# Language-model layer on one core: three score banks, one shared bank for side products, and row sums that travel by transfers

## The chip, the cores and the metric

The kernel runs on 1 core of one Trainium2 chip. The metric is the device time of one execution in microseconds (us); times of several executions are given by their median.

## What is computed

Tokens (8 batches of 1024) pick rows of a table, giving h of 8 x 1024 x 192. Then:

```python
h = h + causal_attention(layernorm(h), Wq, Wk, Wv, Wo)        # 12 heads of 16, softmax(q k / 4) v
x = layernorm(h)
a = channel_attention(x)          # attention over the 16 features of a head: q^T k / sqrt(1024), 12 heads
x = layernorm_global(a + x, ln1)  # mean and variance over all 8*1024*192 numbers
gate = softmax(mean_n(x @ r_w + r_b)); vals, idx = top_k(gate, 2)        # per batch, of 8 experts
m = sum_k vals[k] * (gelu(x @ fc_w[idx[k]] + fc_b) @ proj_w[idx[k]] + proj_b)
h = h + layernorm_global(m + x, ln2)
```

All inputs and the output (8, 1024, 192) are fp32.

## The kernel before

Rows lie in SBUF as tiles of 128 partitions, eight to a batch; `hid` holds all 64. Three stages follow each other, each a block of its own whose engines meet at its end (the seam): **attention**, **channel** attention, **experts** (with the first global norm at the start and the second at the end).

*Attention.* A unit is a group of 4 heads in one batch: 24 units, of two halves of 512 query columns. In a half the loop runs over key tiles of 128 (4 in half 0, 8 in half 1), and in each over the 4 heads; one (key tile, head) is a slot, so half 0 has 16 slots and half 1 has 32. A slot is a SCORE: TensorE multiplies keys by queries into a score bank (L764), ScalarE takes the exponential into `prob` (L599), GpSimd masks diagonal tiles (L546). After the four slots of a key tile TensorE multiplies the previous tile's `prob` by the values (VALUE, L782), into `o_ps`; row 16 of each head's 32 rows there is the sum of the exponentials. EVAC copies `o_ps` to `on`. Between the slots stands the work for later units: MAX, the products of the next unit (L742, L747) and their row maxima on VectorE (L668), over three banks; NEGATE; SHIFT, which turns the negated maxima (TensorE), copies them (ScalarE) and sends them by two transfers into `qs`, where the unit's scores subtract them; QK, PART and STACK, which project queries and keys of the unit after that, split them into bf16 parts and stack these by 12 transfers of 128 KB; V and VALUES, the values; STAT, RSTD, LN and XT, the next batch's layer norm and its transposes. Normalisation is SUMS (TensorE gathers the sums with the matrix `pick`, VectorE takes the reciprocal), SPREAD (ScalarE repeats it over 32 columns), NORM (TensorE transposes that, VectorE multiplies `on` by it). OUT is an output projection of two row tiles, which VectorE adds to `hid`.

The order is one list, `Order.jobs`, made by `step` with a slot number for each side job. Every engine walks the same list and does its part; an engine's queue is in order, so an instruction that waits holds everything behind it. `late` lets ScalarE and VectorE take some jobs one or two SCOREs later. Waits are on counters worked out from the list (`before`). PSUM has 8 banks of 512 columns: 3 for maxima, 2 for scores, 1 each for `o_ps`, `prep_ps` (QK, V, XT) and `side_ps` (SHIFT, SUMS, NORM, OUT):

```python
pe.wait_ge(exp_done, before("SCORE", w, 1, 1))      # with exp_done started at 2: score n waits for exponential n-2
pe.matmul(score_ps[:, w["before"].get("SCORE", 0) % 2, c:HALF], ...)
```

*Tail.* After the last unit come its second half's SUMS, SPREAD, NORM and two OUTs.

*Channel.* `channel_head` normalises batch 0 (STAT, RSTD on GpSimd, LN into `x_rows`), then GRAM (L1086) and XT; then pairs of batches. FOLD on GpSimd adds a batch's eight tiles into `y_sums`.

*Experts.* `global_norm` (VectorE, with two small products of TensorE), column means of `y_sums` on TensorE (L1561), router, choice of experts (`which`), then a loop over batches with hidden and output products. At the end VectorE (batches 3 to 7) and TensorE with ScalarE (batches 0 to 2, 12 chunks of two tiles, L1653, L1654, L1405) form the output rows, which SyncE writes.

## Time and profile before

| | |
|---|---|
| median of 3 executions | 1902.1 us (1891.57 to 1910.42) |
| the profiled execution | 1900.9 us |
| its span, first to last instruction | 1899.2 us |
| mean granted clock of TensorE | 0.960 |
| busy in the span: PE, DVE, ACT, POOL | 1749.2, 1055.7, 902.9, 424.0 us |

PE is TensorE's matmuls, PEld its weight loads, DVE VectorE, ACT ScalarE, POOL GpSimd, SP or SPq SyncE and its queue. `x8` counts instructions. PEclk is the granted clock as a share of full speed. An idle time in brackets names what ended it. A matmul's record runs from its start to a modelled end and overlaps the next one's. An fp32 product shows as two records.

### The profile page before, as it was taken

To read this page: it belongs to the slowest core of one execution; us is meant where nothing else is said; L and a number is where in the kernel's file an instruction comes from. 1 tells how busy PE (TensorE), PEld (TensorE's weight loads), DVE (VectorE), ACT (ScalarE), POOL (GpSimd) and SP (SyncE) were. 2 spreads that over 40 slices of the span, in tenths; PEclk is the share of its full clock that TensorE was granted. 3 is DMA by queue.
4 is the path that set the end of the run, shared out by engine and by line. 5 is a ranking of instruction groups with operands and counts; after the bars stand their busy time and mean duration, and the time that the engine had idled before them with its cause. 6 is when DMAs were issued, how large, how long until landed. Compare 5 with 4: busy or idle time off the path is not lost. (4 is left out here: it accounts for less than half of the span.)

```text
span 1899.2 us, 29832 instructions
## 1 busy us (share of the span) xinstructions
PE 1749.2 (92%) x10950; PEld 1142.5 (60%) x10950; DVE 1055.7 (56%) x2268; ACT 902.9 (48%) x1933; POOL 424.0 (22%) x438
## 2 busy tenths in 40 slices
PE   4799999999999999999999858898599999999998
PEld 2244454444444544445444348787499999999994
DVE  4676766766777667667676246665432322233205
ACT  1166566666666666666666613332233433433331
POOL 3364312211222112112211132221012211222020
PEclk9699999999999999999999879988699999999999
DMA  3455432222234322222231000000222201221004
GB/s 58 67 83 80 63 37 35 34 35 35 35 45 47 45 35 35 35 35 35 34 49 21 1 15 1 1 1 1 72 63 63 63 12 50 62 62 52 12 1 133
DMA packets 59379, 77.88 MB, mean 41 GB/s; under 512 B 10515, under 2 KB 35477, under 8 KB 59253
## 3 DMA queue, kind: packets, MB, share of 16 engines
q1 hardware_dynamic: 56180, 69.92, 22.3%
q0 software_dynamic: 3072, 6.30, 1.6%
q8 instruction: 78, 1.28, 0.3%
q14 instruction: 49, 0.39, 0.1%
HBM read 31.75 MB, written 6.29 MB: 20 GB/s over the span
## 5 line engine op out<-in xcount | busy, mean ns | idle before, releaser
L599 ACT ACTIVATE prob<-score_ps 128x512 f32<-128x512 f32 (+3 forms) x1152 | 531.5, 489 | 365.0 <-PE score_ps L764 356.7
L668 DVE TENSOR_REDUCE maxima<-max_ps 128x1 f32<-128x512 f32 (+3 forms) x912 | 567.3, 655 | 206.8 <-PE max_ps L747 150.3
L764 PE MATMUL score_ps<-qs,ks 98*128 98x512 bf16 (+3 forms) x1152 | 359.9, 333 | 33.0 <-ACT prob L599 27.5
L742 PE MATMUL max_ps<-ks,qs 96*128 96x512 bf16 (+3 forms) x1152 | 354.6, 334 | 11.9 <-DMA ks<-part 10.3
L764 PEld LDWEIGHTS score_ps<-qs,ks 98*128 98x128 bf16 x1152 | 105.0, 100 | 338.1 <-ACT prob L599 245.8
L546 POOL TENSOR_SCALAR_AFFINE_SELECT prob<-prob 128x512 f32<-128x512 f32 x192 | 122.0, 636 | 713.7 <-ACT prob L599 713.6
L1388 ACT ACTIVATE act_h<-fc_ps,fcb 128x512 f32<-128x512 f32 x192 | 131.9, 687 | 312.1 <-PE fc_ps L1593 312.1
L1606 PE MATMUL z_ps<-pj,act_h 128*128 128x192 f32 x1536 | 278.2, 326 | 0.0
L1606 PEld LDWEIGHTS z_ps<-pj,act_h 128*128 128x128 f32 x1536 | 256.3, 189 | 12.7
L782 PE MATMUL o_ps<-prob,v 128*17 128x512 f32 (+3 forms) x2304 | 245.5, 496 | 9.2 <-POOL prob L546 9.2
L1593 PE MATMUL fc_ps<-x1T,fc_high 128*128 128x512 f32 x576 | 223.3, 442 | 4.8 <-DVE fc_low L1467 4.8
L747 PE MATMUL max_ps<-mask,identb 128*128 128x128 bf16 x768 | 152.7, 224 | 0.0
L742 PEld LDWEIGHTS max_ps<-ks,qs 96*128 96x128 bf16 x1152 | 114.4, 99 | 63.3 <-DVE maxima L668 15.5
L1593 PE MATMUL fc_ps<-x1T,fc_low 128*128 128x512 f32 x384 | 152.2, 396 | 0.0
L1486 DVE TENSOR_TENSOR nrm<-z_ps,nrm 128x384 f32 (+1 forms) x32 | 17.8, 556 | 214.4 <-PE z_ps L1606 214.3
L1361 POOL TENSOR_TENSOR nrm<-nrm,ln_b 128x1536 f32 (+1 forms) x8 | 37.1, 4637 | 394.5 <-DVE row_stats L1491 394.5
L1593 PEld LDWEIGHTS fc_ps<-x1T,fc_high 128*128 128x128 f32 x576 | 105.3, 191 | 16.0 <-issue 5.3
L747 PEld LDWEIGHTS max_ps<-mask,identb 128*128 128x128 bf16 x768 | 77.0, 100 | 31.0 <-issue 0.3
L723 PE MATMUL prep_ps<-xT,wqk_sb 96*128 96x512 f32 x184 | 93.8, 634 | 0.0
L782 PEld LDWEIGHTS o_ps<-prob,v 128*17 128x17 f32 x2304 | 39.8, 95 | 80.4 <-ACT prob L599 38.7
L1462 DVE TENSOR_TENSOR x1T<-xt_ps,x1T 128x512 fp32r<-128x512 f32 (+1 forms) x32 | 21.9, 685 | 113.7 <-ACT x1T L1377 113.7
L1593 PEld LDWEIGHTS fc_ps<-x1T,fc_low 128*128 128x128 f32 x384 | 72.9, 190 | 18.2
(185 smaller groups left out, 2006.1 us busy)
## 6 DMA issues: line engine op xcount, KB each, us to landing
qs<-part SPq DMA_DIRECT2D x144, 128.0 KB
ks<-part SPq DMA_DIRECT2D x144, 128.0 KB
pj<-in_pj_w SPq DMA_DIRECT2D x16, 576.0 KB, 5.4
fc_raw<-in_fc_w SPq DMA_DIRECT2D x16, 384.0 KB, 3.7
fc_raw<-in_fc_w SPq DMA_DIRECT2D x32, 192.0 KB, 3.8
out_rows<-nrm SPq DMA_DIRECT2D x16, 384.0 KB, 3.8
qs<-shift_row SPq DMA_DIRECT2D x96, 4.0 KB
pjb<-in_pj_b SPq DMA_DIRECT2D x16, 96.0 KB, 6.1
```

The lines of the kernel that those rows point to most:

```text
L546: pool.affine_select(out=tile, in_=tile, compare_op=ALU.is_ge, fill=0.0, base=0, pattern=[[0, GROUP], [1, P]], channel_multiplier=-1).then ...
L599: act.activation(prob[:, w["before"].get("BLOCK", 0) % PROBS, w["h"], c:HALF], score_ps[:, w["before"].get("SCORE", 0) % 2, c:HALF], ACT.E ...
L668: dve.tensor_reduce(maxima[:, w["t"], w["h"]:w["h"] + heads, w["c"]:w["c"] + 1].rearrange("p h c -> p (h c)"), max_ps[:, n % MAX_BANKS, 0: ...
L723: ins = pe.matmul(prep_bank(order, w), wqk_sb[:, w["g"], k, :], xT[:, k, half_of(w)], start=k == 0, stop=k == KT - 1)
L742: ins = pe.matmul(max_ps[:, n % MAX_BANKS, keys * i:keys * (i + 1)], qs[0:STACK, w["g"], w["h"] + i, P * w["t"]:P * (w["t"] + 1)], ks[0:ST ...
L747: ins = pe.matmul(max_ps[:, n % MAX_BANKS, keys * (i + 1) - P:keys * (i + 1)], identb[:, :], mask[:, :], start=False, stop=True)
L764: pe.matmul(score_ps[:, w["before"].get("SCORE", 0) % 2, c:HALF], ks[:, w["g"], w["h"], P * w["kt"]:P * (w["kt"] + 1)], qs[:, w["g"], w["h ...
L782: ins = pe.matmul(o_ps[32 * h:32 * h + VW, c:HALF], v[:, w["g"], w["kt"], h, :], prob[:, w["before"].get("VALUE", 0) % PROBS, h, c:HALF], ...
L1361: pool.tensor_tensor(rows, rows, ln_b[:, 2, :].unsqueeze(1).to_broadcast([P, TT, D]), ALU.mult).then_inc(finished, 1)
L1388: act.activation(act_h[:, i, :], fc_ps[:, n % FC_BANKS, :], ACT.Gelu_apprx_tanh, bias=fcb[:, batch.odd, i // FT, i % FT:i % FT + 1]).then_ ...
L1593: ins = pe.matmul(fc_ps[:, n % FC_BANKS, :], w[:, i // FT, k, columns], x1T[:, x, HALF * half:HALF * (half + 1)], start=step == 0, stop=st ...
L1606: ins = pe.matmul(z_ps[:, 2 * half + c // 2, D * (c % 2):D * (c % 2 + 1)], act_h[:, i, P * c:P * (c + 1)], pj[:, batch.odd, i // FT, i % F ...
```

## The change

- Scores get three banks; `side_ps` is gone. SHIFT and OUT use `prep_ps`, and their waits become waits on `prep_drained`.
- SUMS is now one transfer that takes the four sum rows of `on` to a tile of 128 x 16; RECIP (VectorE) inverts it; BACK is a transfer to 4 x 512; SPREAD is four transfers that repeat each row over 16 partitions; NORM is VectorE's multiply alone, from SBUF. OUT waits for NORM.
- Slots move: QK to 0 and 8, STACK into six jobs of two transfers, SHIFT of the second half to 5, NORM of a half into the next half or unit, all four OUTs of a batch into the next batch or the tail.
- The last batch of attention also does STAT, RSTD and LN of batch 0 for the channel stage, whose head drops them; the constant rows are set earlier.
- The last FOLD moves into the expert stage; column means are issued between the small products; the first expert load reads `which` directly; the second global norm's output is split by halves, 10 chunks for TensorE and 11 halves for VectorE. The wait for the gates moves behind two transposes.

```diff
-PROBS, MAX_BANKS = 3, 3
+PROBS, MAX_BANKS, SCORE_BANKS = 3, 3, 3
...
-    BANKED = {"QK": "prep", "V": "prep", "XT": "prep", "SHIFT": "side", "SUMS": "side", "NORM": "side", "OUT": "side"}
+    BANKED = {"QK": "prep", "V": "prep", "XT": "prep", "SHIFT": "prep", "OUT": "prep"}
...
             if prep is not None:
-                side += [(1, "QK", dict(g=prep, half=0)), (5, "PART", dict(g=prep, half=0)),
-                         (5, "QK", dict(g=prep, half=1)), (9, "PART", dict(g=prep, half=1)),
-                         (9, "STACK", dict(g=prep))]
+                side += [(0, "QK", dict(g=prep, half=0)), (4, "PART", dict(g=prep, half=0)),
+                         (8, "QK", dict(g=prep, half=1)), (12, "PART", dict(g=prep, half=1)),
+                         *((13 + s, "STACK", dict(g=prep, s=s)) for s in range(3))]
             if g > 0 or outs:
-                side += [(6, "SUMS", dict(g=(g - 1) % G, half=1)), (9, "SPREAD", {}), (12, "NORM", dict(g=(g - 1) % G, half=1))]
-            side.append((3, "SHIFT", dict(g=g, half=1)))
+                side += [(6, "SUMS", dict(g=(g - 1) % G, half=1)), (15, "RECIP", {}), (15, "BACK", {}),
+                         (9, "NORM", dict(g=(g - 1) % G, half=0))]
+            side.append((5, "SHIFT", dict(g=g, half=1)))
+            if g == 0 and outs:
+                side += [(12 + 3 * i, "OUT", dict(pair=i, late=True)) for i in range(2)]
             if next_ln:
                 side += [(1 + 2 * i, "STAT", dict(i=i)) for i in range(TT)]
         else:
-            side += [(6, "SUMS", dict(g=g, half=0)), (9, "SPREAD", {})]
+            side += [(6, "SUMS", dict(g=g, half=0)), (25, "RECIP", {}), (25, "BACK", {}), (30, "SPREAD", {})]
+            if g > 0 or outs:
+                side += [(3, "SPREAD", {}), (22, "NORM", dict(g=(g - 1) % G, half=1))]
             if maxi is not None:
                 side.append((2, "SHIFT", dict(g=maxi, half=0)))
-            side.append((12, "NORM", dict(g=g, half=0)))
             if prep is not None:
                 side.append((28 if g == 1 else 4, "VALUES", dict(g=prep)))
+                side += [(1 + 4 * (s - 3), "STACK", dict(g=prep, s=s)) for s in range(3, SLOTS)]
             if next_ln:
                 side.append((3, "RSTD", {}))
                 side += [(5 + 2 * i, "LN", dict(first=2 * i, tiles=2)) for i in range(4)]
-                side += [(10 + 5 * (2 * k + i), "XT", dict(k=k, half=i)) for k in range(KT) for i in range(NH)]
+                if turns:
+                    side += [(10 + 5 * (2 * k + i), "XT", dict(k=k, half=i)) for k in range(KT) for i in range(NH)]
             if g == 1 and prep is not None:
                 side += [(8 + 4 * i, "V", dict(pair=i)) for i in range(4)]
             if g == 0 and outs:
-                side += [(17 + 6 * i, "OUT", dict(pair=2 + i, late=True)) for i in range(2)]
-            if g == G - 1:
-                side += [(17 + 6 * i, "OUT", dict(pair=i, late=False)) for i in range(2)]
+                side += [(28 + 3 * i, "OUT", dict(pair=2 + i, late=True)) for i in range(2)]
...
     o = Order()
+    o.add("NORM", g=G - 1, half=0)
     o.add("SUMS", g=G - 1, half=1)
+    o.add("RECIP")
+    o.add("BACK")
     o.add("SPREAD")
+    for i in range(2):
+        o.add("OUT", pair=i, late=True)
     o.add("NORM", g=G - 1, half=1)
...
-        step(o, units[g], units[g + 1], units[g + 2], g == 0 and not last, g == 0 and not first)
+        step(o, units[g], units[g + 1], units[g + 2], g == 0, g == 0 and not first, not last)
...
 
     o = Order()
-    o.add("STAT", u=0)
-    o.add("LN", u=0)
+    o.add("KEEP", u=0)
...
-        o.add("FOLD", u=u)
+        if not (last and u):
+            o.add("FOLD", u=u)
...
-            score_ps = pb("score_ps", [P, 2, HALF])
+            score_ps = pb("score_ps", [P, SCORE_BANKS, HALF])
...
-            side_ps = pb("side_ps", [P, HALF])
-            side_ps16 = side_ps[:, :].bitcast(bf16)
+            prep_ps16 = prep_ps[:, :].bitcast(bf16)
 
...
-                            sp.wait_ge(part3_done, before("QK", w))
-                            for s in range(SLOTS):
-                                for dst, which, row in ((qs, Q_PARTS[s], 0), (ks, K_PARTS[s], P // 2)):
-                                    sp.dma_start(dst[DH * s:DH * (s + 1), w["g"], :, :],
-                                                 part[which][row:row + P // 2, w["g"] % 2, :]).then_inc(stacked, 16)
+                            s = w["s"]
+                            if s == 0:
+                                wait(sp, stacked, before("STACK", w, STACK_DMAS // SLOTS))
+                                sp.wait_ge(part3_done, before("QK", w))
+                            for dst, which, row in ((qs, Q_PARTS[s], 0), (ks, K_PARTS[s], P // 2)):
+                                sp.dma_start(dst[DH * s:DH * (s + 1), w["g"], :, :],
+                                             part[which][row:row + P // 2, w["g"] % 2, :]).then_inc(stacked, 16)
...
+                        if kind == "SUMS":
+
+                            sp.wait_ge(o_evacuated, before("EVAC", w, 1, 1))
+                            wait(sp, rsum_done, before("RECIP", w))
+                            sp.dma_start(sums[:, :], on[DH:P:32, w["g"], half_of(w)].rearrange("p (j e) -> p j e", j=32)).then_inc(sums_in, 16)
+                        if kind == "BACK":
+
+                            sp.wait_ge(rsum_done, before("RECIP", w))
+                            wait(sp, sums_spread, before("SPREAD", w, 16 * GROUP))
+                            sp.dma_start(rsum_row[:, :].rearrange("p (j e) -> p j e", j=32), rsum[:, :]).then_inc(rsum_back, 16)
+                        if kind == "SPREAD":
+
+                            sp.wait_ge(rsum_back, before("BACK", w, 16))
+                            wait(sp, normed, before("NORM", w))
+                            for h in range(GROUP):
+                                sp.dma_start(rsum_b[32 * h:32 * h + DH, :],
+                                             rsum_row[h:h + 1, :].unsqueeze(1).to_broadcast([1, DH, HALF])).then_inc(sums_spread, 16)
...
+                act.sem_inc(exp_done, SCORE_BANKS)
                 act.sem_inc(o_evacuated, 1)
...
+                            dve.wait_ge(sums_in, before("SUMS", w, 16))
+                            wait(dve, rsum_back, before("BACK", w, 16))
+                            apart(dve)
+                            dve.reciprocal(rsum[:, :], sums[:, :]).then_inc(rsum_done, 1)
                         if kind == "NORM":
-                            dve.wait_ge(side_filled, before("side", w, 1, 1))
-                            dve.tensor_tensor(on[:, w["g"], half_of(w)], on[:, w["g"], half_of(w)], side_ps[:, :],
-                                              ALU.mult).then_inc(side_drained, 1)
+                            dve.wait_ge(sums_spread, before("SPREAD", w, 16 * GROUP))
+                            dve.tensor_tensor(on[:, w["g"], half_of(w)], on[:, w["g"], half_of(w)], rsum_b[:, :],
+                                              ALU.mult).then_inc(normed, 1)
                         if kind == "OUT":
-                            dve.wait_ge(side_filled, before("side", w, 1, 1))
+                            dve.wait_ge(prep_filled, before("prep", w, 1, 1))
                             rows = hid[:, bass.ds(TT * (b - w["late"]) + 2 * w["pair"], 2), :]
-                            dve.tensor_tensor(rows, side_ps[:, 0:2 * D].rearrange("p (t d) -> p t d", d=D), rows,
-                                              ALU.add).then_inc(side_drained, 1)
...
-                            pe.matmul(score_ps[:, w["before"].get("SCORE", 0) % 2, c:HALF],
+                            pe.matmul(score_ps[:, w["before"].get("SCORE", 0) % SCORE_BANKS, c:HALF],
...
-                        if kind == "SUMS":
-
-                            pe.wait_ge(o_evacuated, before("EVAC", w, 1, 1))
-                            for t in range(4):
-                                ins = pe.matmul(side_ps[:, GROUP * t:GROUP * (t + 1)], on[:, w["g"], HALF * w["half"] + P * t:HALF * w["half"] + P * (t + 1)],
-                                                pick[:, :], start=True, stop=True)
-                            ins.then_inc(side_filled, 1)
-                        if kind == "NORM":
-
-                            pe.wait_ge(sums_spread, before("NORM", w, 1, 1))
-                            for t in range(4):
-                                ins = transpose(side_ps[:, P * t:P * (t + 1)],
-                                                rsum_b[:, t, :, :].rearrange("p h c -> p (h c)"), ident[:, :])
-                            ins.then_inc(side_filled, 1)
                         if kind == "OUT":
+                            pe.wait_ge(normed, before("NORM", w))
                             for t in range(2):
                                 i = 2 * w["pair"] + t
                                 for g in range(G):
-                                    ins = pe.matmul(side_ps[:, D * t:D * (t + 1)], on[:, g, P * i:P * (i + 1)],
+                                    ins = pe.matmul(prep_ps[:, D * t:D * (t + 1)], on[:, g, P * i:P * (i + 1)],
                                                     wo_sb[:, g, :], start=g == 0, stop=g == G - 1)
-                            ins.then_inc(side_filled, 1)
+                            ins.then_inc(prep_filled, 1)
...
-            WRITE_ORDER = (3, 0, 4, 5, 1, 6, 7, 2)
+            CHUNKS = 10
+            HALVES = [(b, half) for b in range(B) for half in range(NH)]
+            BY_PE, BY_DVE = HALVES[:CHUNKS // 2], HALVES[CHUNKS // 2:]
...
+                load([sp.value_load(which[0:1, c:c + 1], min_val=0, max_val=E - 1) for c in range(TOP)], 0)
...
+                pool.tensor_tensor(x1[:, 0:4, :], nrm[:, last:last + 4, :], nrm[:, last + 4:last + 8, :], ALU.add).then_inc(last_folded, 1)
...
-                averages(0, MOMENTS)
-
...
+                def column_means(batches):
+                    for b in batches:
+                        for k in range(KT):
+                            ins = pe.matmul(z_ps[0:KD, 1, B * k + b:B * k + b + 1], y_sums[:, b, KD * k:KD * (k + 1)],
+                                            average[:, 0:1], start=True, stop=True)
+                    return ins
+
+                column_means(range(0, 4))
+                mean_of_means(0, MOMENTS)
+                column_means(range(4, 6))
+                mean_of_spread(0, MOMENTS)
+                column_means(range(6, B - 1))
+                pe.wait_ge(last_folded, 3)
+                column_means(range(B - 1, B)).then_inc(small_pe, 1)
```

## Rows read from the trace of the kernel before

**Rows 1.** Stretches: start:end, us, then busy (and count) of PE, PEld, DVE, ACT, POOL; PEclk, DMA share, GB/s.
```profile
78.90:210.10 131.20, 122.18 (x852) 56.93 (x852) 91.40 (x178) 80.17 (x176) 69.92 (x82) 0.98 0.44 72
...
339.40:467.30 127.90, 123.89 (x892) 61.23 (x888) 90.75 (x183) 81.20 (x178) 25.75 (x35) 1.00 0.32 38
...
637.90:651.90 14.00, 13.80 (x109) 7.05 (x105) 9.17 (x19) 9.85 (x23) 4.87 (x7) 1.00 0.01 4
...
651.90:680.40 28.50, 27.88 (x196) 13.52 (x192) 20.03 (x37) 16.84 (x35) 3.08 (x6) 1.00 0.47 55
...
1071.00:1096.80 25.80, 21.26 (x144) 8.96 (x140) 2.06 (x4) 15.81 (x35) 2.85 (x5) 1.00 0.01 1
...
1371.80:1861.60 489.80, 489.80 (x2617) 443.47 (x2618) 129.80 (x182) 173.69 (x242) 89.89 (x23) 0.99 0.16 45
```

**Rows 2.** Order of time, TensorE, one unit: start, us, line, tile, count, idle before.
```profile
645.21 1.00 PE L790 MATMUL side_ps<-pick,on 128*128 128x4 f32 x8
...
646.07 0.32 PE L764 MATMUL score_ps<-qs,ks 98*128 98x384 bf16 x1
...
650.07 0.61 PE L705 MATMUL side_ps<-ident,rsum_b 128*128 128x128 f32 x4
...
650.51 0.22 PE L764 MATMUL score_ps<-qs,ks 98*128 98x128 bf16 x1
...
652.33 0.38 PE L742 MATMUL max_ps<-ks,qs 96*128 96x512 bf16 x1
...
653.03 0.39 PE L764 MATMUL score_ps<-qs,ks 98*128 98x512 bf16 x1 [0.31 <-ACT prob L599]
...
676.51 0.38 PE L742 MATMUL max_ps<-ks,qs 96*128 96x512 bf16 x1
...
677.10 0.28 PE L764 MATMUL score_ps<-qs,ks 98*128 98x256 bf16 x1 [0.21 <-ACT prob L599]
```

**Rows 3.** Groups by line: count | busy us, mean ns | idle before, releaser.
```profile
L804 PE MATMUL side_ps<-wo_sb,on 128*128 128x192 f32 x384 | 69.3, 331 | 1.4 <-DVE on L687 0.8 <-DVE hid L692 0.7
...
L790 PE MATMUL side_ps<-pick,on 128*128 128x4 f32 x384 | 50.0, 253 | 2.8 <-ACT on L607 2.8
```

**Rows 4.** Order of time at the start of the expert stage, all engines.
```profile
1346.24 0.59 POOL L951 TENSOR_TENSOR act_h<-fold 128x192 f32<-128x192 f32 x1
...
1347.37 1.89 DVE L1425 BATCH_NORM_AGGREGATE moments<-row_stats 128x2 f32<-128x384 f32 x1 [3.55 <-PEq L820]
...
1356.49 0.60 DVE L1448 TENSOR_SCALAR xmean<-z_ps,a_n,c_f 96x8 f32<-96x8 f32 x2 [2.55 <-PE z_ps L1561]
...
1360.06 0.63 SPq L1302 DMA_DIRECT2D which_row<-which  x1
...
1361.71 0.60 PE L1571 MATMUL z_ps<-best_row,one_row 1*128 1x16 f32 x2 [4.24 <-DMA which_row<-which]
...
1363.26 1.17 SPq L1311 DMA_DIRECT2D fc_raw<-in_fc_w  x2
```

**Rows 5.** Transfers issued by SyncE from shift_row: ns of one issue, lowest, median, highest.
```profile
L478 SPq DMA_DIRECT2D qs<-shift_row x14: 572/573/653, 600.8 to 729.1; - x14
```

**Rows 6.** Order of time, tail of attention and start of the channel stage.
```profile
1097.53 1.37 PE L790 MATMUL side_ps<-pick,on 128*128 128x4 f32 x8 [1.14 <-ACT on L607]
...
1101.86 3.68 PE L804 MATMUL side_ps<-wo_sb,on 128*128 128x192 f32 x12 [0.78 <-DVE on L687]
...
1108.45 0.56 DVE L692 TENSOR_TENSOR hid<-side_ps,hid 128x384 f32<-128x384 f32 x1 [2.31 <-PE side_ps L804]
...
1121.69 4.62 PE L1086 MATMUL gram_ps<-x_rows 128*96 128x193 f32 x16 [13.28 <-DVE x_rows L1009]
```

**Rows 7.** Order of time in the last 30 us.
```profile
1870.03 1.82 DVE L1536 SCALAR_TENSOR_TENSOR nrm<-nrm,overall,hid 128x1536 f32<-128x1536 f32 x1
...
1890.99 0.49 ACT L1405 ACTIVATE nrm<-fc_ps 128x384 f32<-128x384 f32 x1 [1.83 <-PE fc_ps L1654]
...
1895.64 0.49 ACT L1405 ACTIVATE nrm<-z_ps 128x384 f32<-128x384 f32 x1 [1.83 <-PE z_ps L1654]
```

168 lines of the change are left out of this document (84 added, 84 removed).

## Prediction

> **What bounds the kernel now.** I read the profile in this order: stretches cut by stage, the costliest groups, the order of TensorE's instructions in two short windows, and the seams between stages. The stretches [rows 1] show three regimes. Attention repeats: one batch takes 127.9 us (339.4 to 467.3), with TensorE busy for 123.9 of them, VectorE 90.8, ScalarE 81.2. The expert stage (1371.8 to 1861.6) has TensorE busy throughout, and the diff leaves its loop alone. Between them lie seams where TensorE is idle. Eight batches of attention are over half the time, so the question there is whether TensorE's order of instructions is full.
>
> Busy time can't answer that, because a matmul's record runs into its successor's; starts can. The four row-sum products (eight records) start at 645.21 and the next matmul at 646.07: 0.86 us of TensorE's queue, though the record says 1.00. The four transposes of NORM take 650.07 to 650.51, 0.44 us [rows 2]. A key product of 512 columns followed by a ready instruction takes 0.22 us (652.33 is followed by one only at 653.03, released by ScalarE's exponential): 0.48 us lost waiting for one of two score banks. I walked one unit (four heads of one batch, 42.5 us, 637.92 to 680.41) this way. In its second half (from 651.9) six such places, the first at 652.33 and the last at 676.51 (next start 677.10, 0.37 lost), sum to 1.5 us; the first half adds about 0.5. So some 2.0 us of a unit are waits for a score bank, about 1.0 us are fixed gaps of 0.09 between kinds of matmul, and the remaining 39 are products. **TensorE's queue is the bound of attention**, with a small toll to the score banks.
>
> **The change part by part.** A positive number is a gain.
>
> 1. *Row sums and their broadcast leave TensorE.* SUMS and NORM occur 48 times each (the 384 records of SUMS are eight for each) [rows 3]. At 0.86 and 0.44 us of queue, 47 of them (the last lies in the tail, below) free 47 x 1.30 = 61.1 us, one for one, since the queue is full. In their place SyncE issues six transfers for each half: one that gathers four rows of `on` into 128 partitions, one back, four that broadcast. Cover: SUMS is issued at slot 6 and RECIP stands at slot 15 or 25; SPREAD is issued at slot 30 or 3 and NORM stands at 9 or 22. No transfer from SBUF to SBUF of this shape is in the trace. The nearest is `which_row`: issued at 1360.06, its reader starts at 1361.71, 1.65 us [rows 4]. One issue holds SyncE for 0.57 us [rows 5]. Tightest case, NORM of the first half: RECIP at slot 25 of a second half, some 20 us into it; BACK lands 2 us on; SPREAD is issued from slot 30 for 2.3 us and lands 1.7 later, about 27 us, that is 1 or 2 us into the next half; NORM is at slot 9, 7 us in. Margin 5 us. The other order goes past STACK: BACK waits behind three STACK pairs (the DMA share is 0.47 over a 28.5 us half [rows 1], 13 us for six pairs, so 2.2 us each), lands some 7 us into the second half, and SPREAD some 11; NORM is due near 18. SyncE is held meanwhile, with `STACK` 3 to 5 behind it, which are wanted only by the next unit. So I cost the transfers at nothing inside the batches. VectorE keeps one reciprocal of 16 columns and one multiply of 512; ScalarE loses its broadcast copy.
>    The Trainium skill ("DMA: Bandwidth & Descriptors", section on the anatomy of one DMA) puts a fixed cost of about 2.0 us on a DMA of GpSimd's path, most of it completion. The row's 1.65 us is near that; by the page's figure the tail below would be 1 us longer and the margins would still hold.
>
> 2. *The third score bank.* It lets TensorE run one more score ahead while ScalarE works off what queued during a value or projection block. ScalarE is busy 81.2 of 127.9 us, so it is not short on average; it comes late only after TensorE was long away. At 652.33 the score would go at once, since its bank was released an exponential earlier. I take 1.8 of the 2.0 us for each unit, for 22 units 39.6 us; bounds 0 (VectorE takes over as the last to release) and 2.4 (all waits). VectorE would be busy 90.8 of some 115 us, 0.79, so it has room, but its maxima come in bursts; hence not the whole. Batch 0 has GpSimd at 69.9 busy us of 131.2 [rows 1], since it gathers the other batches' rows between masks; when its halves shrink the masks come late, for which I take off 3 us. Term: 36.6.
>
> 3. *The last two units* have no projections to fill TensorE (1071.0 to 1096.8: TensorE 21.3 busy by records, ScalarE 15.8, in 25.8 us). Here the two banks make a ping-pong of score and exponential. Two output projections leave this half for the tail too; the 32 of the kernel share 69.3 us, 2.2 each [rows 3]. I take 7.5 us beyond part 1: about 4 the projections, the rest banks. Bounds 0 and 15.
>
> 4. *One bank for QK, V, XT, SHIFT and OUT.* Their slots are three or more apart, and a bank is drained one to two scores after it is filled; OUT at 31 and QK at 0 touch, at most 0.3 us for each batch. SHIFT moves from slot 3 to 5, behind a projection; I estimate that its row lands 9.5 us into a half that lasted 14.0 [rows 1] and will last some 12. Nothing. If that cover were gone, the second half's first score would wait for the transfer.
>
> 5. *The tail of attention.* Before, 1097.53 to 1101.86, 4.3 us, lead from row sums to the first projection [rows 6]. Now the hops are SUMS 1.65, BACK 1.65, SPREAD 3 x 0.57 + 1.65, and about 1.0 for the reciprocal and the multiply: 7.7 us. Projections 0 and 1 lie under them. Loss 3.4 us, bounds 1 and 7.
>
> 6. *Layer norm of batch 0 for the channel stage* moves into the last batch of attention, onto VectorE, beside TensorE's queue. The first `gram` product started at 1121.69, 12.7 us after the last residual add ended at 1109.01 [rows 6]. It will start right after the stage's seam: 12.0 us, bounds 10 and 13, the lower if the weights land after they are wanted.
>
> 7. *Start of the expert stage* [rows 4]. The last fold on GpSimd (ends 1346.83) held the seam, VectorE having idled for 3.55 us: 3.0 us. The column means no longer stand between VectorE's constants and `xmean` (idle 2.55): 2.4 us. The first expert load goes by `which` rather than by its copy (1361.71 back to the issue): 1.6 us. Term 7.0, bounds 4 and 8.
>
> 8. *The end* [rows 7]. TensorE's share goes from 12 chunks to 10. The last evacuation started at 1895.64 and the one two before at 1890.99: 4.6 us. VectorE takes 11 halves at (0.91 + 0.91), from 1870.03 to about 1890, still ahead of it. Term 4.6, bounds 2 and 6 (the writes need a full stream of transfers near the end).
>
> Sum: 61.1 + 36.6 + 7.5 - 3.4 + 12.0 + 7.0 + 4.6 = 125.4 us. The profiled execution took 1900.9 (span 1899.2 and 1.7 around it), so 1775.5; the median of before is 1.2 above that execution: **1777 us**.
>
> **Rivals.** (a) *The third bank buys nothing*: the wait passes to VectorE's maxima or to the shared bank. For it: VectorE's maxima with reduce, projections' subtractions and adds take 20 of 28.5 us in a second half [rows 1], and will have less time. Then part 2 is 0 and part 3 half: 1777 + 36.6 + 3.7 = 1817. (b) *The banks cost more than I read*: part 2 at 2.4 us for a unit, part 3 at 15: 1777 - 16 - 7.5, 1753, and with the other parts at their better bounds 1747. (c) *TensorE isn't the bound*: then 61.1 and 36.6 go, and the seams' gain alone stays, 1777 + 98 + 7.5 = 1882. Against it stand the starts, which are packed at fixed distances in [rows 2].
>    The Trainium skill ("Perfetto Trace Analysis", section "Identifying the Most-Contended Engine") says that matmul busy time is no good measure and weight-load busy time a better one; in [rows 1] weight loads are busy 61.2 of 127.9 us, under VectorE's 90.8, and by that reading VectorE would be the bound and (c) the result. The distances of starts speak against this.
>    (d) *Slower*: the chain of transfers comes late. Each time NORM waits on VectorE, the maxima queued behind it stop, three banks fill, and TensorE stands. It decides from 5 us of extra latency on; to eat the 124 us gain takes 124/24 = 5.2 us more for each unit, and 6 us make it 1777 + 24 x 6 = 1921. It needs hops of four times the 1.65 us; against it is the DMA queue's idle in first halves.
>
> **How the numbers follow.** Forecast as worked (1750 to 1800) 0.62; (a) 0.21; (b) 0.10; (c) 0.04; (d) 0.03. The range leaves out (c) and (d) and what of (a) has a late tail too: 1747 (b) to 1825, which is (a) with parts 5, 6 and 7 at their worse bounds. Faster by over 1%: 0.93; within 1% (about what a measurement of this kernel can tell from no change), that is (c), at its edge: 0.04; slower by over 1%: 0.03.
>
> **What would show it.** In the changed profile: a batch of about 114.5 us; matmuls at fixed distances, no score waiting for ScalarE outside the last batch; VectorE not idle before NORM; 7 to 8 us from the last evacuation to the last two projections; `gram` under 1 us after the seam; idle of VectorE before `xmean` gone; the last evacuation ending 21 us after VectorE's first final output (26 before). I would be wrong if scores or maxima keep waits of 1 us or more for each unit, or if NORM or OUT waits for a transfer.

## The result and the profile after

The changed kernel takes **1837.59 us** (median of 4, 1826.45 to 1846.88); the kernel before, run beside it, 1903.57 us (median of 4). The ratio is 0.9668, 95% interval [0.9622, 0.9713]: 66 us faster. The forecast was 1777 us, with 1747 to 1825 as its range. The profiled execution is the longest of the four, 1846.88 us (span 1845.1).

Cut at the same events in both traces (the first product into `score_ps`, last score, last residual add, first `gram`, last statistics of the channel stage, first expert product, end), the spans are as follows. The first product into `score_ps` is a transpose of batch 0; the first score starts 56.4 us behind it before (at 78.9 us) and 56.8 us behind it after (at 79.5), so the second row holds this head too.

| stage, us | before | after | gain | forecast |
|---|---|---|---|---|
| up to the first product into `score_ps` | 22.5 | 22.7 | -0.2 | 0 |
| head and scores of attention | 1072.0 | 1024.9 | 47.1 | 105.2 |
| tail, last score to last residual add | 14.5 | 24.2 | -9.7 | -3.4 |
| to the first `gram` product | 12.7 | 0.5 | 12.2 | 12.0 |
| channel stage | 222.1 | 225.7 | -3.6 | 0 |
| to the first expert product | 28.0 | 23.8 | 4.2 | 7.0 |
| to the end | 527.4 | 523.4 | 4.0 | 4.6 |
| sum | 1899.2 | 1845.1 | 54.1 | 125.4 |

58 of the missing 71 us lie in the head and the scores. (The profiled execution lies 9 us above its kernel's median; by the medians 61 us are missing.) Batch 0 gained nothing: its scores took 131.2 us before and 131.7 after. Stretches of the changed kernel, columns as in [rows 1]: one batch; a second half of group 1; the second half of group 2; the 6.8 us behind it; the expert stage; the last half.

```profile
334.66:457.60 122.94, 118.02 (x821) 56.07 (x817) 88.31 (x183) 75.43 (x172) 26.28 (x35) 0.97 0.50 47
639.57:665.42 25.85, 25.60 (x185) 12.79 (x182) 19.66 (x38) 15.66 (x34) 3.94 (x7) 1.00 0.65 68
432.80:457.60 24.80, 21.51 (x161) 7.59 (x157) 18.96 (x38) 15.23 (x34) 4.12 (x7) 0.98 0.71 72
457.60:464.40 6.80, 6.80 (x29) 3.60 (x26) 1.51 (x4) 3.15 (x6) 0.00 (x0) 0.56 0.52 18
1321.70:1811.50 489.80, 489.80 (x2618) 443.43 (x2619) 128.36 (x184) 173.51 (x242) 87.70 (x23) 0.99 0.16 45
1031.00:1048.10 17.10, 14.63 (x100) 3.54 (x96) 1.11 (x3) 14.40 (x33) 2.53 (x4) 1.00 0.46 18
```

The batch is 122.9 us against 127.9 in [rows 1], where 114.5 was forecast. The half of group 1 is packed (25.60 of 25.85 busy, 28.5 us before). The half of group 2, with fewer products, is not: TensorE stands for 3.3 of 24.8 us. Right behind it the granted clock is 0.56, near the lower level of 1.2 GHz, for 6.8 us; it falls so six times between 330 and 950 us, once in each batch, five times for 6.8 us and once for 10.3. Who waits there is seen in order of time; first VectorE, then SyncE's queue, then TensorE with its weight loads:

```profile
450.71 0.69 DVE L709 TENSOR_TENSOR on<-on,rsum_b 128x512 f32<-128x512 f32 x1 [1.50 <-DMA rsum_b<-rsum_row]
...
453.83 0.25 DVE L706 RECIPROCAL rsum<-sums 128x16 f32<-128x16 f32 x1 [1.23 <-DMA sums<-on]
```

```profile
433.26 0.63 SPq L485 DMA_DIRECT2D qs<-part  x1
...
436.50 0.60 SPq L485 DMA_DIRECT2D ks<-part  x1
437.19 0.56 SPq L502 DMA_DIRECT2D rsum_row<-rsum  x1
...
443.60 2.51 SPq L508 DMA_DIRECT2D rsum_b<-rsum_row  x4
...
447.49 1.84 SPq L497 DMA_DIRECT2D sums<-on  x1
```

```profile
452.05 0.10 PEld L764 LDWEIGHTS max_ps<-ks,qs 96*128 96x128 bf16 x1 [1.53 <-DVE maxima L688]
...
452.06 0.39 PE L764 MATMUL max_ps<-ks,qs 96*128 96x512 bf16 x1 [1.34 <-POOL prob L573]
...
454.69 0.39 PE L764 MATMUL max_ps<-ks,qs 96*128 96x512 bf16 x1 [0.92 <-DVE maxima L688]
...
458.00 3.62 PE L745 MATMUL prep_ps<-xT,wqk_sb 96*128 96x512 f32 x4
```

Six STACK transfers go out ahead of BACK (437.19); SPREAD is issued at 443.60, after SyncE had waited 3.2 us for BACK to land, and frees NORM at 450.71. SUMS, behind SPREAD on the same queue, is issued at 447.49 and makes the next reciprocal late as well. VectorE stops twice, its maxima behind it, and TensorE after it. (The row at 452.06 names GpSimd's mask, which ended at the same moment; in the kernel this product waits for VectorE's maxima, as its weight load at 452.05 says.) In the batch shown the two waits stand in the second half of group 2 only, since those of groups 0 and 1, with the same chain, are over 4 us longer under XT's and V's products (26.4 and 25.9 against 21.8 us where nothing waits). The query projection at 458.00 then lasts 3.62 us, against 1.92 where the clock is up.

The tail, which answers to [rows 6], all engines in order of time (the last evacuation is the first row):

```profile
1049.55 0.60 ACT L628 ACTIVATE on<-o_ps 128x512 f32<-128x512 f32 x1 [1.41 <-PE o_ps L804]
...
1050.18 0.60 SPq L497 DMA_DIRECT2D sums<-on  x1
...
1052.49 0.62 SPq L502 DMA_DIRECT2D rsum_row<-rsum  x1
...
1054.77 2.45 SPq L508 DMA_DIRECT2D rsum_b<-rsum_row  x4
...
1061.30 0.69 DVE L709 TENSOR_TENSOR on<-on,rsum_b 128x512 f32<-128x512 f32 x1 [3.92 <-DMA rsum_b<-rsum_row]
...
1062.14 4.18 PE L813 MATMUL prep_ps<-wo_sb,on 128*128 128x192 f32 x12 [5.35 <-DVE on L709]
...
1066.97 4.21 PE L813 MATMUL prep_ps<-wo_sb,on 128*128 128x192 f32 x12 [0.65 <-DVE hid L714]
...
1072.28 2.84 PE L1095 MATMUL gram_ps<-x_rows 128*96 128x193 f32 x16 [1.11 <-DVE x_rows L995]
```

From the issue of SUMS to the projection it takes 12.0 us (7.7 forecast, 4.3 before): 2.0 for SUMS, 2.3 for BACK, 6.5 for SPREAD. What SPREAD is short of shows in two stretches of 4 us, the first with SPREAD alone, the second under STACK (last two columns: DMA share, GB/s):

```profile
1056.80:1060.80 4.00, 0.00 (x0) 0.00 (x0) 0.56 (x1) 0.00 (x0) 0.00 (x0) 1.00 0.81 27
```

```profile
434.00:438.00 4.00, 3.75 (x34) 1.67 (x37) 3.98 (x8) 3.81 (x9) 0.61 (x1) 1.00 0.87 130
```

The DMA engines are as busy, but move 27 GB/s instead of 130. SPREAD's 64 packets of 2 KB take 1.04 us at the median, where those of the second stretch take 0.24: each of the four transfers reads one partition of `rsum_row` sixteen times. (The Trainium skill, "SBUF — State Buffer", section "Door 1: The DMA port swizzle", says that a transfer's bandwidth depends on how many of SBUF's 16 ports its partitions reach, and its table puts partitions 0 to 3 on one port, with 27.6 GB/s measured for transfers of 1 MiB; "DMA: Bandwidth & Descriptors", section "Where 436 GB/s comes from", gives 435 GB/s for all 16, from which 27 for one port is an estimate. The row's 27 agrees.)

Start of the expert stage and the end, answering to [rows 4] and [rows 7]:

```profile
1298.68 1.89 DVE L1443 BATCH_NORM_AGGREGATE moments<-row_stats 128x2 f32<-128x384 f32 x1 [0.74 <-PEq L829]
...
1306.13 0.60 DVE L1466 TENSOR_SCALAR xmean<-z_ps,a_n,c_f 96x8 f32<-96x8 f32 x2
...
1309.74 0.66 SPq L1316 DMA_DIRECT2D which_row<-which  x1
...
1312.34 1.90 SPq L1322 DMA_DIRECT2D fc_raw<-in_fc_w  x3
...
1321.70 1.22 PE L1626 MATMUL fc_ps<-x1T,fc_high 128*128 128x512 f32 x2 [5.18 <-DVE fc_low L1485]
```

```profile
1838.36 0.96 DVE L1565 TENSOR_TENSOR nrm<-nrm,c_b 128x768 f32<-128x768 f32 x1
...
1840.32 0.49 ACT L1423 ACTIVATE nrm<-fc_ps 128x384 f32<-128x384 f32 x1 [1.83 <-PE fc_ps L1685]
```

### The profile page after: what moved, and what is told of

The parts are those of the page before. It is cut to its first block and busy times, and to the rows that moved or that the text cites. A ratio compares the mean times of both kernels' runs of the same rounds, so it can differ in the third digit from the quotient of the medians.

```text
span 1845.1 us, 28981 instructions
## 1 busy us (share of the span) xinstructions
PE 1695.0 (92%) x10362; PEld 1097.4 (59%) x10362; DVE 1035.2 (56%) x2275; ACT 854.3 (46%) x1883; POOL 426.5 (23%) x437
## 5 line engine op out<-in xcount | busy, mean ns | idle before, releaser
L621 ACT ACTIVATE prob<-score_ps 128x512 f32<-128x512 f32 (+3 forms) x1152 | 509.1, 493 | 364.6 <-PE score_ps L786 360.4
L688 DVE TENSOR_REDUCE maxima<-max_ps 128x1 f32<-128x512 f32 (+3 forms) x912 | 552.7, 652 | 199.9 <-PE max_ps L769 173.2
L764 PE MATMUL max_ps<-ks,qs 96*128 96x512 bf16 (+3 forms) x1152 | 364.4, 341 | 36.2 <-DVE maxima L688 23.6
L786 PE MATMUL score_ps<-qs,ks 98*128 98x512 bf16 (+3 forms) x1152 | 365.4, 337 | 6.3 <-DMA qs<-shift_row 3.2
L573 POOL TENSOR_SCALAR_AFFINE_SELECT prob<-prob 128x512 f32<-128x512 f32 x192 | 126.5, 659 | 668.4 <-ACT prob L621 668.3
L1639 PEld LDWEIGHTS z_ps<-pj,act_h 128*128 128x128 f32 x1536 | 256.3, 189 | 12.7
L769 PE MATMUL max_ps<-mask,identb 128*128 128x128 bf16 x768 | 157.1, 229 | 0.0
L1626 PEld LDWEIGHTS fc_ps<-x1T,fc_high 128*128 128x128 f32 x576 | 105.2, 191 | 16.4 <-issue 5.6
L745 PE MATMUL prep_ps<-xT,wqk_sb 96*128 96x512 f32 x184 | 102.3, 684 | 0.8
L813 PE MATMUL prep_ps<-wo_sb,on 128*128 128x192 f32 x384 | 76.1, 351 | 10.6 <-DVE on L709 6.1
```

The lines of the kernel that those rows point to most:

```text
L573: pool.affine_select(out=tile, in_=tile, compare_op=ALU.is_ge, fill=0.0, base=0, pattern=[[0, GROUP], [1, P]], channel_multiplier=-1).then ...
L621: act.activation(prob[:, w["before"].get("BLOCK", 0) % PROBS, w["h"], c:HALF], score_ps[:, w["before"].get("SCORE", 0) % SCORE_BANKS, c:HALF],
L688: dve.tensor_reduce(maxima[:, w["t"], w["h"]:w["h"] + heads, w["c"]:w["c"] + 1].rearrange("p h c -> p (h c)"), max_ps[:, n % MAX_BANKS, 0: ...
L745: ins = pe.matmul(prep_bank(order, w), wqk_sb[:, w["g"], k, :], xT[:, k, half_of(w)], start=k == 0, stop=k == KT - 1)
L764: ins = pe.matmul(max_ps[:, n % MAX_BANKS, keys * i:keys * (i + 1)], qs[0:STACK, w["g"], w["h"] + i, P * w["t"]:P * (w["t"] + 1)], ks[0:ST ...
L769: ins = pe.matmul(max_ps[:, n % MAX_BANKS, keys * (i + 1) - P:keys * (i + 1)], identb[:, :], mask[:, :], start=False, stop=True)
```

## The experiments

Theory L: the chain of transfers is late in one second half of three, and that wait, with the clock that it costs, is most of what misses. Rival B: the third bank or the shared bank brings less than forecast. The kernel before, run beside them, took 1897 to 1898 us.

**Two ways to make the chain early.** `recip_early` moves the reciprocal and BACK of a first half ahead of the STACK transfers; `narrow_spread` shortens SPREAD (it leaves out 15 of the 16 rows of each broadcast, so the normalisation of those is left out).

```diff
-                ... (15, "RECIP", {}), (15, "BACK", {}), ...
+                ... (12, "RECIP", {}), (12, "BACK", {}), ...
```

> The changed kernel with one thing moved: in first halves RECIP and BACK stand at slot 12, ahead of the STACK transfers, not at 15 behind them. Theory (late transfers): in the second half of group 2 NORM waits 1.5 us on VectorE for SPREAD and RECIP 1.2 us for SUMS, because BACK and then SPREAD queue behind STACK; maxima stop, TensorE stands for about 3 us, its clock then falls to half for 6.8 us, about 6 us lost in each batch. So here SPREAD is issued some 5 us earlier, that half goes from 24.8 to about 22 us, the next half from 19.6 to about 17, and the kernel gains 30 to 45 us on the changed kernel. Rival (VectorE's throughput): that half holds neither V nor XT, so VectorE with 19.0 busy of 24.8 us is the bound; the order of transfers changes less than 5 us.

```diff
-    sp.dma_start(rsum_b[32 * h:32 * h + DH, :],
-                 rsum_row[h:h + 1, :].unsqueeze(1).to_broadcast([1, DH, HALF])) ...
+    sp.dma_start(rsum_b[32 * h:32 * h + 1, :], rsum_row[h:h + 1, :]) ...
```

> Each of the four SPREAD transfers moves 1 row instead of repeating it over 16 partitions, all waits stay; this leaves 15 of 16 rows of the broadcast out, so rows are not normalised. Theory (late transfers, priced by SPREAD's 64 packets of 2 KB that take about 1.04 us each): the DMA share of a half falls by 4 us of all engines, NORM no longer waits, no fall of the clock after group 2, and the tail is 3 to 4 us shorter as well: 35 to 50 us less than the changed kernel. Rival (VectorE's throughput): only the tail's 3 to 4 us.

Measured: `recip_early` 1805.22 us, ratio to before 0.9509 [0.9474, 0.9545]; `narrow_spread` 1806.21, 0.9524 [0.9488, 0.956]. Either alone brings nearly the same: by the ratios 30 and 27 us, by the medians 32 and 31. The first lies at the lower edge of what was expected (30 to 45), the second below it (35 to 50). `recip_early`, one batch, group 2's second half, and VectorE's reciprocal and NORM over two batches (count, busy, mean, idle before):

```profile
438.33:555.84 117.51, 114.69 (x821) 54.70 (x818) 88.00 (x183) 74.99 (x172) 26.72 (x35) 1.00 0.52 49
...
651.51:673.35 21.84, 20.79 (x161) 7.59 (x158) 18.59 (x36) 15.23 (x34) 4.56 (x7) 1.00 0.72 81
```

```profile
L709 DVE TENSOR_TENSOR on<-on,rsum_b 128x512 f32<-128x512 f32 x12 | 8.2, 681 | 0.0
...
L706 DVE RECIPROCAL rsum<-sums 128x16 f32<-128x16 f32 x12 | 2.9, 239 | 0.0
```

The waits are gone, the half is 21.8 instead of 24.8 us, and the clock stays up: the first half behind it is 17.0 us in place of 19.6. The DMA engines carry the same bytes at nearly the same share (0.52 for 0.50), so what changed is when the transfers go out. SPREAD goes out 7.0 us into the half in place of 10.8. It no longer waits for BACK to land; ten other issues of SyncE stand between the two:

```profile
416.22 0.60 SPq L502 DMA_DIRECT2D rsum_row<-rsum  x1
...
423.53 2.47 SPq L508 DMA_DIRECT2D rsum_b<-rsum_row  x4
```

In `narrow_spread` SPREAD goes out as late as in the changed kernel, 10.8 us in, but lands sooner: in the tail it takes 3.5 us instead of 6.5.

**More partitions to read from.** `four_rows` issues BACK four times, to four rows for each head, and SPREAD reads all sixteen.

```diff
-            rsum_row = sb("rsum_row", [GROUP, HALF], f32)
+            rsum_row = sb("rsum_row", [COPIES * GROUP, HALF], f32)      # COPIES is 4
```

> BACK is issued four times, to 4 rows for each head instead of 1, and each SPREAD transfer reads 4 different partitions 4 times each instead of one partition 16 times; same result. Theory (a packet takes 1.04 us because 16 of them read one partition at once): packets of SPREAD fall to about 0.3 us, SPREAD lands 3 us earlier, against it stand three more issues of 0.6 us; the stall in group 2's second half shrinks from 3.2 us to 1 or less, 15 to 40 us gained. Rival (a packet's time goes by its bytes or by the write side): 1.04 us stays and the three more issues make it no faster or slower by up to 10 us.

Measured: 1843.93 us, 0.9711 [0.9668, 0.9754], no gain. SPREAD's 64 packets in the tail fall from a median of 1.04 to 0.16 us, and all packets of 2 KB between 200 and 900 us from a mean of 342 to 201 ns, so the one partition that was read was the reason for their length. But three more issues stand on SyncE's queue (2.40 us for BACK in the tail), still behind STACK; SPREAD goes out 11 to 13 us into the second half of group 2, which keeps its 24.4 to 26.5 us. In the tail BACK takes 3.6 us for 2.3 and SPREAD 5.2 for 6.5, from issue to reader.

**The queue or the reciprocal's slot?** `stack_behind` leaves the reciprocal and puts the six STACK transfers behind BACK; `norm_late` moves NORM alone.

```diff
-                         *((13 + s, "STACK", dict(g=prep, s=s)) for s in range(3))]
+            if prep is not None:        # after RECIP and BACK in the list
+                side += [(15, "STACK", dict(g=prep, s=s)) for s in range(3)]
```

> The changed kernel with one thing moved: the six transfers of STACK that stand ahead of BACK on SyncE's queue stand right behind it; the reciprocal stays where the change put it. If the queue ahead of BACK made NORM late, the second half of group 2 falls from 24.7 to about 22 us, the clock no longer falls, and the time is within 0.5% of the 1805 us of the early reciprocal. If the reciprocal's own late place was it, there is still a wait of VectorE ahead of NORM of over 1 us and 1825 to 1840 us.

```diff
-                side += [(3, "SPREAD", {}), (22, "NORM", dict(g=(g - 1) % G, half=1))]
+                side += [(3, "SPREAD", {}), (28 if g == G - 1 else 22, "NORM", dict(g=(g - 1) % G, half=1))]
```

> The changed kernel with the NORM of group 2's second half due at score tile 28 in place of 22, 4.6 us later; the transfers stay where they are. NORM's own wait of 1.5 us goes. If that wait was the whole cause, 1805 to 1812 us. If SUMS, which stands behind the late SPREAD on SyncE's queue, makes the reciprocal at tile 25 late by itself, that wait of 1.2 to 2.7 us stays, the second half of group 2 stays over 23 us, and the time lies between, 1815 to 1835 us.

Measured: `stack_behind` 1816.81 us, 0.9582 [0.9547, 0.9617]; `norm_late` 1842.57, 0.9719 [0.9685, 0.9754]. The same two lines over two batches, of the changed kernel and of `norm_late`:

```profile
L709 DVE TENSOR_TENSOR on<-on,rsum_b 128x512 f32<-128x512 f32 x12 | 8.2, 682 | 3.7 <-DMA rsum_b<-rsum_row 3.7
...
L706 DVE RECIPROCAL rsum<-sums 128x16 f32<-128x16 f32 x12 | 3.0, 249 | 2.4 <-DMA sums<-on 2.4
```

```profile
L709 DVE TENSOR_TENSOR on<-on,rsum_b 128x512 f32<-128x512 f32 x12 | 8.2, 682 | 0.0
...
L706 DVE RECIPROCAL rsum<-sums 128x16 f32<-128x16 f32 x12 | 3.0, 250 | 6.3 <-DMA sums<-on 6.3
```

NORM's wait does not vanish when NORM is moved: 3.7 + 2.4 = 6.1 us become 6.3 at the reciprocal. The chain SPREAD, SUMS, reciprocal on one queue is late as a whole; moving NORM alone does not help, bringing SPREAD out or down earlier does. `norm_late` was expected to lie between; it brought nothing. `stack_behind` brings over half of `recip_early`'s gain in the ratio (0.9668 to 0.9582, against 0.9509), less than the "within 0.5%" expected: over two batches VectorE still waits 0.7 + 2.0 = 2.7 us, and two first halves take 19.5 and 18.7 us in place of 17.0:

```profile
L710 DVE TENSOR_TENSOR on<-on,rsum_b 128x512 f32<-128x512 f32 x12 | 8.2, 683 | 0.7 <-DMA rsum_b<-rsum_row 0.7
...
L707 DVE RECIPROCAL rsum<-sums 128x16 f32<-128x16 f32 x12 | 3.0, 250 | 2.0 <-DMA sums<-on 2.0
```

BACK goes out 4.4 us into the half in the changed kernel, 1.6 in `stack_behind` and 0.3 before the half begins in `recip_early`; SPREAD goes out at 10.8, 8.9 and 7.0. So the order of the queue is half or more of the cause, and the reciprocal's slot the rest: 54% by the ratios, 64% by the medians, about 50% by SPREAD's start. The intervals don't settle it closer.

**What each part is worth.** `two_banks` is the changed kernel with two score banks, `two_early` is `recip_early` with two; `four_maxima` is `two_early` with the freed bank given to the maxima; `own_bank` is `two_early` with the freed bank given to SHIFT and OUT, as before the change; `tensor_sums` keeps three score banks and the shared bank but makes SUMS and NORM on TensorE again, through the shared bank.

```diff
-PROBS, MAX_BANKS, SCORE_BANKS = 3, 3, 3
+PROBS, MAX_BANKS, SCORE_BANKS = 3, 3, 2       # two_banks, two_early, own_bank; four_maxima: 3, 4, 2
```

> The changed kernel with two banks for scores, one bank of PSUM idle. Forecast's step (third bank worth 1.8 us for each unit): 35 to 45 us slower than the changed kernel. Rival (the wait has passed to others, VectorE's maxima above all): 0 to 15 us slower. From the changed kernel's trace, where second halves fell by 1.2 us more than the products that left and first halves by less, I expect some 25 us.

> The early reciprocal with two banks for scores. If the third bank is worth what the forecast gave it by itself (1.8 us for each pair of halves), this is 1805 + 37 = 1842 us. If with two banks the waits for a score bank take up what the leaving sums set free, so that the sums and the third bank pay only together, it stays near the 1880 us that two banks gave with the late reciprocal: 1870 to 1880 us, and a pair of group 1 lasts 41.6 us instead of 39.1.

> The early reciprocal, the freed bank given to the maxima: four banks there, two for scores. If only the scores wait for a bank, it is that of two score banks and three for maxima (the run beside it) within 0.5%. If VectorE's maxima hold TensorE too (waits for them of 0.2 to 0.5 us stand in the first halves), it is 10 to 20 us faster than that run, and if they are the greater hold, as fast as three and three, 1805 us.

```diff
+    BANKED = {..., "SHIFT": "side", "OUT": "side"}                    # own_bank
+    BANKED = {..., "SHIFT": "prep", "SUMS": "prep", "NORM": "prep", "OUT": "prep"}    # tensor_sums
+    side += [(6, "SUMS", ...), (9, "SPREAD", {}), (11, "NORM", ...)]  # tensor_sums, a first half; SHIFT at 4, OUT at 13 and 15
```

> The early reciprocal, two banks for scores, and shift rows and output projections in a bank of their own again, as before the change; only the row sums go by transfers. If sharing the bank costs nothing once the sums have left it, this is the 1872.8 us of the kernel with two score banks within 0.5%, and its halves are the same within 0.2 us. If the shared bank held TensorE (it is asked for five times in a first half), first halves of 13.0 us in place of 13.97 and 15 to 25 us less.

> Three banks for scores and the shared bank stay; the row sums go back to TensorE (SUMS and NORM as matmuls through the shared bank, SPREAD on ScalarE). If TensorE's work sets the pace once the third bank is there, as the forecast had it, each half pays its 1.30 us again: 45 halves, 58 us, less the some 10 us that the tail gets back, so about 1850 us against the 1805 us of the kernel with the early reciprocal. If TensorE was not what the third bank left as the limit, the sums cost less than half of that: 1815 to 1830 us. If the shared bank now makes the sums wait behind projections, over 1870 us.

| | score banks | sums | shift and output | us | ratio to before | head and scores, us |
|---|---|---|---|---|---|---|
| before | 2 | TensorE | own bank | 1898 | 1 | 1072.0 |
| `own_bank` | 2 | transfers | own bank | 1874.2 | 0.9895 [0.9853, 0.9936] | 1051.2 |
| `two_early` | 2 | transfers | shared | 1872.8 | 0.9878 [0.9847, 0.991] | 1055.1 |
| `four_maxima` | 2 (4 maxima) | transfers | shared | 1873.4 | 0.9884 [0.9853, 0.9914] | 1050.6 |
| `two_banks` | 2 | transfers, late | shared | 1880.1 | 0.9903 [0.9871, 0.9935] | 1064.9 |
| `recip_early` | 3 | transfers | shared | 1805.2 | 0.9509 [0.9474, 0.9545] | 982.3 |
| `tensor_sums` | 3 | TensorE | shared | 1933.7 | 1.0191 [1.016, 1.0222] | 1123.2 |

The forecast gave 61 us to the sums and 37 to the bank. Taken in the order that these runs allow, the split is another. With two banks the sums' leaving, with the moved slots, gains 21 us (1072.0 to 1051.2), and the third bank, once they are gone, 73 (1055.1 to 982.3). What the bank would bring while the sums stay on TensorE is not measured: `tensor_sums`, the run for it, is held by the shared bank (below), and with a bank of their own for the side products three score banks would make nine (three for maxima, three for scores, `o_ps`, `prep_ps`, `side_ps`). `two_banks` is 42 us slower than the changed kernel by the medians, where the forecast's step said 35 to 45 and I had expected 25. One unit shows where the 61 us went: `two_early`, and `recip_early`, against 42.49 us before.

```profile
512.68:554.32 41.64, 39.80 (x276) 17.91 (x272) 27.59 (x51) 25.38 (x56) 7.64 (x11) 1.00 0.42 44
```

```profile
599.26:638.38 39.12, 38.35 (x276) 18.63 (x273) 27.05 (x51) 24.48 (x56) 7.78 (x11) 1.00 0.42 46
```

The unit lost 2.6 us of products, but only 0.85 us of time while two banks stayed: with less between the scores, TensorE waits more for ScalarE (1.6 us in this unit by its records, 0.7 before). By starts of matmuls, time beyond the products' own distances is 3.5 us in the unit before, 5.2 in `two_early`, 2.7 in `recip_early`. `own_bank` shows that, with two score banks, sharing the bank costs nothing measurable once the sums have left (the medians differ by 1.4 us, inside both intervals, with the shared bank ahead; in the traces the first half of group 0 is 0.6 us shorter with a bank of its own). `four_maxima` equals `two_early` half by half in batches 2 to 6, so the maxima did not hold the two-bank kernel. `tensor_sums` is slower than before: with the sums in it, the shared bank is asked for five to seven times in 16 slots, in place of three to five. In order of time, a first half of `tensor_sums`:

```profile
543.33 1.05 PE L795 MATMUL prep_ps<-pick,on 128*128 128x4 f32 x8 [1.28 <-ACT shift_row L599]
...
546.12 3.23 PE L728 MATMUL prep_ps<-xT,wqk_sb 96*128 96x512 f32 x4
...
551.14 0.66 PE L710 MATMUL prep_ps<-ident,rsum_b 128*128 128x128 f32 x4 [0.69 <-DVE rest L659]
```

SUMS waits for the bank, and the clock falls behind the wait in first halves of groups 1 and 2 (the projection takes 3.23 us); in batches 2 to 5 the first halves take 17.5 to 20.1 us instead of 13.1 to 17.0, those of group 0 at a full clock. Another placing might do better; I tried only this one. Of what was expected of it only the last case, over 1870 us, is met.

**The tail.** `tail_tensor` is `recip_early`, with the last half's sums on TensorE in the tail alone.

```diff
-    o.add("SUMS", ...); o.add("RECIP"); o.add("BACK"); o.add("SPREAD"); OUT 0, OUT 1; o.add("NORM", ...)
+    o.add("SUMS_T", ...); OUT 0; o.add("SPREAD_T"); OUT 1; o.add("NORM_T", ...)
```

> The early reciprocal; only in the tail after the last batch are the sums of the last half made by TensorE again (SUMS, SPREAD on ScalarE, NORM by transposes), the batches keep the transfers. If the transfers of the tail cost the 10 us that the traces show between the last evacuation and the last projection (21.6 us against 11.6), 1793 to 1796 us, and about 11 us between these two points. If they cost the 3.4 us of the forecast, 1801 us.

Measured: 1803.8 us, 0.9504 [0.9473, 0.9535]: the tail is 19.6 us instead of 22.1, 2.5 us, which the medians can't tell. Both expectations missed (10 and 3.4 us). Of the 7.6 us by which the tail of `recip_early` has grown, 5.1 are there without any transfer: projections 0 and 1 came into it, 2.2 us each and 0.65 between, and one ran at the lower clock (the second row below).

```profile
1010.48 1.74 PE L833 MATMUL prep_ps<-pick,on 128*128 128x4 f32 x8 [0.80 <-ACT on L642]
1012.58 4.21 PE L848 MATMUL prep_ps<-wo_sb,on 128*128 128x192 f32 x12 [0.35 <-DVE rsum_t L727]
1017.44 2.22 PE L848 MATMUL prep_ps<-wo_sb,on 128*128 128x192 f32 x12 [0.65 <-DVE hid L735]
1020.31 0.66 PE L748 MATMUL prep_ps<-ident,rsum_b 128*128 128x128 f32 x4 [0.65 <-DVE hid L735]
```

The best kernels are these two: `recip_early`, which with the reciprocal and BACK moved by three slots is some 30 us under the change as given, and `tail_tensor`.

## Why the prediction was right or wrong, step by step

1. *Row sums leave TensorE, 61.1 us, transfers at nothing: this step failed*, in two places. First, "so I cost the transfers at nothing inside the batches": BACK was to land 7 us into the second half and SPREAD 11, NORM due near 18. In the trace BACK's reader starts 10.8 us in (443.60, the half begins at 432.8), 3.2 of it in waiting for BACK to land behind STACK; and NORM's place came at 16.4, not near 18, as the half had become shorter, so NORM, at 17.9, was late by 1.5. SPREAD was priced at 3.4 us from issue to reader, after `which_row`, one row; it takes 6.5 alone and 7.1 here. With the wait at the reciprocal and the clock this is 5.4 us in the batch shown (122.9 against 117.5) and 42.6 us of head and scores in these two traces (1024.9 against 982.3 in `recip_early`, 1.6 of them ahead of the first score); between the kernels it is some 30 us, by the ratios. It is rival (d)'s mechanism, in one second half of three, and I had given it 0.03 and a price only as a whole. Second, "one for one, since the queue is full" did not hold with two score banks, where the step, with the moved slots, is worth 21 us; whether it holds with three no run shows.
2. *Third bank, 36.6 us*: given the first step it is worth 73 in the scores, the last two units included, and 67.6 on the medians. The two terms and step 3 were forecast at 105.2 together and gave 89.7 once the transfers were on time. Measured in this order the first term was too large by a factor of three and the second, with step 3, too small (44.1 forecast for the two); the sum is 15.5 too high, about 1.0 us for each unit (39.1 where 38.1 follows). In `recip_early` TensorE still waits in that unit 0.4 us for VectorE's maxima and 0.4 for its negated maxima, where the unit before had neither wait; the rest of the 1.0 stays open.
3. *Last two units*: the last half went from 24.0 to 17.1 us, group 1's two from 37.0 to 29.4, group 2's first from 14.2 to 8.0. Together 20.7 us, of which parts 1 and 2 claim some 8.8: 12 against the 7.5 forecast, inside the bounds of 0 and 15. The first half of group 2 had a granted clock of 0.64 before and 1.00 after, so part of its 6.2 us may be the clock's.
4. *One bank for all*: nothing, as forecast, by `own_bank` with two score banks; no run shows it with three. With the sums in it too, the bank holds TensorE (`tensor_sums`).
5. *Tail*: -3.4 forecast, -9.7 measured, beyond its bound of 7. SUMS and BACK took 2.0 and 2.3 us for the 1.65 each; SPREAD 6.5 for 3.4; and after 5.35 us of idle both last projections ran at the lower clock, 4.2 us each, where before one took 3.68 ([rows 6]) and the other 2.22.
6. *Layer norm of batch 0*: 12.0 forecast, 12.2 measured; `gram` starts 0.5 us behind the seam.
7. *Expert stage's start*: 4.2 for 7.0. The idle before the aggregate fell from 3.55 to 0.74 as said, 2.8 us. From the aggregate to `xmean` it is 7.45 instead of 9.12 us, 1.7 for 2.4: other small waits took the place. The first load follows `which_row` by 2.60 instead of 3.20 us, 0.6 for 1.6; and from that load to the first product it takes 9.36 us for 8.54, which gives 0.8 back.
8. *End*: 4.0 for 4.6 from the first expert product on; the last evacuation starts 1.96 us behind VectorE's last start, so TensorE with ScalarE is still last, as said.

The channel stage, at nothing in the forecast, is 3.6 us longer in this execution. It took 222.0 to 222.4 us in five of the traces and 225.0 to 228.5 in the other eight, with the same code in all but the kernel before; its last products ran at a lower clock here (8.80 us for 7.13). Which of the two an execution shows I can't say. Of the rivals, (a) fell: without the bank the changed kernel loses some 42 of its 66 us (`two_banks`). (b) had its sign right, more from the bank, but on top of the sums' 61 us, which with two banks were not there. (c) describes the kernel with two banks better than I allowed, 21 us of the 61. The Trainium skill's rule behind (c) ("Perfetto Trace Analysis", section "Identifying the Most-Contended Engine", weight loads rather than matmul time) would still name VectorE: in `recip_early` weight loads are busy 54.70 of 117.51 us and VectorE 88.00. The trace disagrees: by starts only 2.7 of the 39.1 us of a unit lie beyond the products' own distances.

With the chain on time 27 us of the forecast still miss in the trace of `recip_early` (1800.8 us, where the forecast's sum gives 1773.8): 15.5 in head and scores, 4.2 in the tail, 3.6 in the channel stage, 2.9 at the start of the expert stage, 0.8 at the end. Its median, 1805, lies inside the stated range. So the late chain alone carried the result out of the range; the other terms, each off by less, did the rest.

## What to carry to other kernels

Work that moves from a full engine to transfers is free only if its chain meets its deadline in the queue it is issued on: write down for each hop what is queued ahead of it, bytes as well as issues, and take the deadline from the kernel as it will be, with its halves shortened. Two changes that relieve the same pair of engines need not be worth apart what each is given in a sum: run the corners with one of them undone. A short wait of TensorE can cost twice, once as time and once as clock behind it, so look for the granted clock in the stretch after a wait.

## What the hardware showed beyond that

- Four broadcasts, each of which reads one partition sixteen times, moved 27 GB/s at a DMA share of 0.81, their 2 KB packets 1.04 us at the median; with four partitions for each to read from, the packets took 0.16 us.
- About 3.3 us of TensorE's idle inside 24.8 us was followed by 6.8 us at a granted clock of 0.56; 1.05 us of idle in 21.84 (`recip_early`) by none.
- A hop from SBUF to SBUF on an empty queue, issue to reader, was 2.0 and 2.3 us (SUMS, BACK); behind six transfers of 128 KB it was 6.4 us, the last 3.2 of them SyncE's wait for the landing.
